# Attention kernel in two layers: value products, maxima, relative pieces and bulk transfers placed anew within a group

## The edit

Four things change together. The value products of a chunk, four heads for each half of the queries, stand in the third steps of heads 0 and 2 in place of 1 and 2, and the accumulated result is copied out by halves. The maxima are placed by an account of what each step costs TensorE and VectorE, in units 1 to 29 (before: 4 to 31, by weights), and the last turn stands at the end of its own group. The q and k projections stand three units sooner, the relative pieces four to five, the reciprocals one later, and `norm` and `proj` four later. The transfers into `qm` and `km` are issued at the end of the group before, and the saves and placings are spread over more units.

```diff
     return out
+def fixed_work(at):
+    pe = [PE_STEP if k < 2 else PE_VALUES * len(VALUES_AT.get(u % HPG, ())) for u in range(UNITS) for k in range(3)]
+    dve = [DVE_AT.get((u, k), 0) for u in range(UNITS) for k in range(3)]
+    for n in range(3 * UNITS):
+        for kind, arg in at[n // 3][n % 3]:
+            pe[n] += PE_TIME[kind]
+            dve[n] += DVE_TIME.get((kind, arg), DVE_TIME.get(kind, 0))
+    return pe, dve
+def place_pieces(at):
+    rest = max_pieces()
+    pe, dve = fixed_work(at)
+    first, last = 3 * MAX_UNIT, 3 * LAST_MAX + 3
+    own_pe, own_dve = (sum(time[kind] for kind, _ in rest) for time in (PE_TIME, DVE_TIME))
+    rate = (sum(dve[first:last]) + own_dve) / (sum(pe[first:last]) + own_pe)
+    out = [[list(step) for step in unit] for unit in at]
+    t = work = 0.0
+    for n in range(first, last):
+        t, work = t + pe[n], work + dve[n]
+        coming = pe[n + 1] if n + 1 < last else 0
+        room = 2 + (n % 3 == 2)
+        while rest and (rest[0][0] == "turn" or n == last - 1 or room and work + 0.35 < rate * (t + coming)):
+            kind, arg = rest.pop(0)
+            room -= kind == "max"
+            out[n // 3][n % 3].append((kind, arg))
+            t, work = t + PE_TIME[kind], work + DVE_TIME[kind]
+    return out
 def round_pieces(s):
     at = [[[], [], []] for _ in range(UNITS)]
-    places = {**V_AT, **QK_AT, **{(10 + 2 * n, 2): ("norm", n) for n in range(2)}}
+    places = {**V_AT, **QK_AT, **{(14 + 2 * n, 2): ("norm", n) for n in range(2)}}
     if s % GPI == 0:
-        places.update({(14 + n, 0): ("proj", n) for n in range(3)})
+        places.update({(18 + n, 1): ("proj", n) for n in range(3)})
     if s % GPI == 1:
-        places.update({(2 + 2 * n, 2): ("xt", n) for n in range(4)})
-        places.update({(10, 1): ("gn", 0), (13, 1): ("gn", 1)})
-    places[0, 1] = ("turn", HPG - 1)
+        places.update({(3 + 2 * n, 2): ("xt", n) for n in range(4)})
+        places.update({(10, 1): ("gn", 0), (12, 1): ("gn", 1)})
+    places[UNITS - 1, 2] = ("turn", HPG - 1)
     for (u, step), piece in places.items():
         at[u][step].append(piece)
-
-    rest = max_pieces()
-    steps = [(u, k, (1 if k < 2 else 1.3 * (u % HPG in (1, 2))) + sum(SHARE[kind] for kind, _ in at[u][k]))
-             for u in range(MAX_UNIT, UNITS) for k in range(3)]
-    total, left = len(rest), sum(weight for _, _, weight in steps)
-    every = total / left
-    due = 0
-    for u, k, weight in steps:
-        due += weight * every
-        while rest and total - len(rest) < due - 0.2:
-            at[u][k].append(rest.pop(0))
-    at[UNITS - 1][2] += rest
-    return at
-
-
-MAX_UNIT = 4
-SUMS_AT, REC_AT = (4, 0), (8, 0)
+    return place_pieces(at)
+MAX_UNIT, LAST_MAX = 1, 30
+SUMS_AT, REC_AT = (5, 0), (9, 0)
+VALUES_AT = {0: (0,), 2: (1,)}
+COPY_AT = {1: 0, 3: 1}
+PE_STEP, PE_VALUES = 0.24, 1.25
+PE_TIME = {"max": 0.24, "turn": 0.12, "rel": 2.0, "qk": 0.95, "q2": 0, "v": 0.95, "vt": 0.8, "norm": 0.25, "proj": 1.9, "xt": 0.6, "gn": 0.4}
+DVE_TIME = {"max": 0.7, "turn": 0.28, "rel": 0.92, ("qk", 1): 1.4, "q2": 1.9, "vt": 0.85, "norm": 0.7, "proj": 0.7, "xt": 1.4, ("gn", 0): 0.8, ("gn", 1): 1.2}
+DVE_AT = {**{(u, 0): 0.7 for u in COPY_AT}, (7, 0): 0.8}
 V_AT = {(1, 2): ("v", 0), (3, 1): ("vt", 0)}
-QK_AT = {(17, 0): ("qk", 0), (18, 0): ("qk", 1), (21, 2): ("q2", 0),
-         (24, 0): ("rel", 0), (26, 0): ("rel", 1), (28, 0): ("rel", 2), (30, 0): ("rel", 3)}
-
-SHARE = {"qk": 0, "v": 1, "q2": 0, "vt": 0, "rel": -1, "turn": 0, "norm": 0, "proj": 0, "xt": -1, "gn": -1}
+QK_AT = {(14, 0): ("qk", 0), (15, 0): ("qk", 1), (17, 2): ("q2", 0),
+         (19, 2): ("rel", 0), (21, 0): ("rel", 1), (23, 0): ("rel", 2), (25, 0): ("rel", 3)}
 BODY = [round_pieces(s) for s in range(GPR)]
 FIRST_IMAGE = [(0, ("xt", n)) for n in range(4)] + [(0, ("gn", 0)), (0, ("gn", 1))]
 BEFORE_TABLES = len(FIRST_IMAGE) + 2
 FIRST = (FIRST_IMAGE + [(0, piece) for piece in QK_AT.values()]
          + [(0, piece) for piece in V_AT.values()] + [(1, piece) for piece in QK_AT.values()]
-         + [(0, piece) for piece in max_pieces()])
+         + [(0, piece) for piece in max_pieces() + [("turn", HPG - 1)]])
 LAST = [("norm", n) for n in range(2)] + [("proj", n) for n in range(3)]
 FIRST_NO = {}
...
             def load_tab(layer):
                 sp.dma_start(tab[:], w_tab[:, 2 * layer:2 * layer + 2]).then_inc(tab_loaded, 16)
-            def place_m(j, half):
-
-                if half == 0:
-                    sp.dma_start(qm[0:HD, j, :].bitcast(F32), qk_a[j:GC:HPG, :]).then_inc(m_placed[j], 16)
-                    sp.dma_start(km[0:HD, j, :].bitcast(F32), qk_a[GC + j:P:HPG, :]).then_inc(m_placed[j], 16)
-                else:
-                    sp.dma_start(qm[M_W:M_W + W, j, :].bitcast(F32), rel_a[0][j:P:HPG, :]).then_inc(m_placed[j], 16)
-                    sp.dma_start(qm[M_H:M_H + H, j, :].bitcast(F32), rel_a[1][j:P:HPG, :]).then_inc(m_placed[j], 16)
+            def place_m(j):
+                sp.dma_start(qm[0:HD, j, :].bitcast(F32), qk_a[j:GC:HPG, :]).then_inc(m_placed[j], 16)
+                sp.dma_start(km[0:HD, j, :].bitcast(F32), qk_a[GC + j:P:HPG, :]).then_inc(m_placed[j], 16)
+                sp.dma_start(qm[M_W:M_W + W, j, :].bitcast(F32), rel_a[0][j:P:HPG, :]).then_inc(m_placed[j], 16)
+                sp.dma_start(qm[M_H:M_H + H, j, :].bitcast(F32), rel_a[1][j:P:HPG, :]).then_inc(m_placed[j], 16)
             def save_qk(n):
...
             def place_w(p, j):
                 sp.dma_start(qs[p][WROW:P, j, :].bitcast(F32), d_w[:, :, j].rearrange("a w t -> (a w) t")).then_inc(s_placed, 16)
-            def place_h(p, done):
-
-                sp.wait_ge(h_saved, 16 * 2 * (done + 1))
+            def place_h(p):
                 sp.dma_start(qs[p][HROW:HROW + 2 * KH, :, :].bitcast(F32), d_h[p, 0].rearrange("a h j t -> (a h) j t")).then_inc(s_placed, 16)
             def place_max(j, p, turn_no, i):
...
             sp.wait_ge(pool_set, POOL_STACKS)
             read(sp, FIRST_NO[0, ("rel", 3)], 0)
             for j in range(HPG):
-                place_m(j, 0)
-                place_m(j, 1)
+                place_m(j)
             sp.wait_ge(qkb_ready, 1)
             for n in range(3):
                 save_qk(n)
...
             sp.wait_ge(w_saved, 16 * 2)
             for j in range(HPG):
                 place_w(0, j)
-            place_h(0, 0)
-            for j in range(HPG - 1):
+            sp.wait_ge(h_saved, 16 * 2)
+            place_h(0)
+            sp.wait_ge(qkb_ready, 2)
+            for j in range(HPG):
                 place_max(j, 0, FIRST_NO[0, ("turn", j)], 0)
+                place_m(j)
             with sp.Fori(0, ROUNDS) as i:
                 for s in range(GPR):
                     group, p = i * GPR + s, (s + 1) % 2
-                    place_max(HPG - 1, s % 2, BODY_NO[s, ("turn", HPG - 1)], i)
-                    place_m(0, 0)
-                    sp.wait_ge(qkb_ready, group + 2)
-                    place_m(0, 1)
                     for u in range(UNITS):
-                        c, j = u // HPG, u % HPG
-                        if u < 22 and u not in (13, 17, 21):
+                        if u in (4, 6, 7, 9, 10, 12, 14, 15, 18, 20, 21):
                             sp.wait_ge(scores_ready, i * (GPR * UNITS * 2) + 2 * (s * UNITS + u) + 2)
-                        if u < 2 * (HPG - 1):
-                            place_m(1 + u // 2, u % 2)
-                        if u in (6, 7, 8):
-                            save_qk(u - 6)
+                        if u == 0:
+                            sp.wait_ge(s_placed, 16 * N_S * (group + 1))
+                        if u == 2:
+                            sp.wait_ge(qkb_ready, group + 2)
+                        if u in (0, 2, 4):
+                            save_qk(u // 2)
+                        if u in (6, 7):
+                            save_w(u - 6)
                         if u in (9, 10):
-                            save_w(u - 9)
+                            save_h(p, u - 9)
                         if u == 11:
-                            save_h(p, 0)
-                        if u == 12:
-                            save_h(p, 1)
-                        if u == 13:
                             sp.wait_ge(qk_saved, 16 * N_QK * (group + 2))
-                        if u in (13, 15):
-                            place_k(p, u - 13)
-                        if u in (14, 16):
-                            place_q(p, u - 14)
+                        if u in (11, 14):
+                            place_k(p, 2 * (u == 14))
+                        if u in (12, 15):
+                            place_q(p, 2 * (u == 15))
                         if u == 17:
                             sp.wait_ge(w_saved, 16 * 2 * (group + 2))
-                        if u in (17, 18, 19, 20):
-                            place_w(p, u - 17)
-                        if u == 21:
-                            place_h(p, group + 1)
```

(56 more changed lines are left out.)

## The computation

```python
qkv = x.reshape(N, HW, C) @ w_qkv + b_qkv            # HW = 1024, C = 192
attn = jnp.einsum('bqd,bkd->bqk', q, k) * scale
bias_h = jnp.einsum('nhwc,hkc->nhwk', q4, r_h)
bias_w = jnp.einsum('nhwc,wkc->nhwk', q4, r_w)
attn = attn + bias_h[..., :, None] + bias_w[..., None, :]
attn = jax.nn.softmax(attn, axis=-1)
out = jnp.einsum('bqk,bkd->bqd', attn, v)
...
x = x + attention(_gn(x), ...)                       # twice
```

## Where the time went without the edit

| | us |
|---|---|
| median of 3 runs | 4131.34 (4117.11 to 4141.47) |
| the profiled execution's own time | 4118.12 |
| its span | 4116.4 |
| TensorE busy (PE) | 3734.8 (91%) |
| VectorE busy (DVE) | 2720.2 (66%) |
| ScalarE busy (ACT) | 1977.5 (48%) |
| mean share of the 16 DMA engines in 3500 us of the loop | 0.48 |
| mean granted TensorE clock | 0.914 of full |

### One profiled run, no edit

How to read it: one execution, slowest core, us unless ns; L and a number is a source line. 1 busy time by engine, 2 the same in 40 slices (tenths; PEclk the granted TensorE clock), 3 DMA queues, 4 the chain that set the end, 5 groups by cost and what they waited for, 6 DMA issues and landing times.

```text
span 4116.4 us, 77932 instructions
## 1 busy us (share of the span) xinstructions
PE 3734.8 (91%) x24531; PEld 1961.5 (48%) x24531; DVE 2720.2 (66%) x4762; ACT 1977.5 (48%) x3423; POOL 404.4 (10%) x195
## 2 busy tenths in 40 slices
PE   3999899989999999999999999999999999999998
PEld 1444445445444454545445454444545444444544
DVE  4766676666667676766667667666676666667665
ACT  0245454554545445544545554445454554545444
POOL 3010011000100010011000100010011001100100
PEclk7799999999999999998989999999898999999998
DMA  4444554355445543544355445444554355345543
GB/s 121 100 115 105 144 126 114 95 135 138 104 110 132 123 121 101 144 122 116 99 131 140 102 116 133 122 114 108 142 129 110 97 148 134 94 121 136 126 103 99
DMA packets 201346, 491.04 MB, mean 119 GB/s; under 512 B 60828, under 2 KB 101812, under 8 KB 191092
## 3 DMA queue, kind: packets, MB, share of 16 engines
q1 hardware_dynamic: 159984, 438.91, 41.7%
q10 hardware_dynamic: 40908, 46.49, 5.1%
HBM read 202.86 MB, written 193.97 MB: 96 GB/s over the span
## 4 chain that ended last, share of the span: by engine, by line
PE 58%; DVE 18%; DMA 11%; issue 6%; ACT 4%; ACTq 2%; SPq 1%; DVEq 0%; POOL 0%; POOLq 0%
PE ps_u L960 14%; PE ps_m L924 13%; DVE mx L701 11%; PE ps_s L950 10%; PE ps_m L916 10%; DMA rsum<-rec_b 4%; PE ps_m L882 4%; DMA qs<-d_h 4%; PE ps_m L979 2%; DVE rel_b L696 2%; ACT rel_a L541 2%; PE ps_m L891 2%; DMA sums<-att 2%; ACT probs L588 1%; PE ps_m L965 1%
## 5 line engine op out<-in xcount | busy, mean ns | idle before, releaser
L588 ACT ACTIVATE probs<-ps_s 128x512 f32<-128x512 f32 x3072 | 1730.8, 597 | 1547.4 <-PE ps_s L950 1023.9
L701 DVE TENSOR_REDUCE mx<-ps_m 128x1 f32<-128x512 f32 x3136 | 1983.6, 681 | 316.6 <-PE ps_m L924 309.0
L924 PE MATMUL ps_m<-km,qm 80*128 80x512 f32 x3136 | 1476.8, 483 | 118.0 <-DVE rel_b L696 57.5
L950 PE MATMUL ps_s<-qs,ks 128*128 128x512 f32 x3072 | 1296.3, 440 | 76.4 <-ACT probs L588 41.7
L924 PEld LDWEIGHTS ps_m<-km,qm 80*128 80x128 f32 x3136 | 621.7, 201 | 995.9 <-DVE mx L701 365.0
L960 PE MATMUL ps_u<-probs,vv 128*32 128x512 f32 x6176 | 901.2, 658 | 26.7 <-DVE att L797 26.2
L950 PEld LDWEIGHTS ps_s<-qs,ks 128*128 128x128 f32 x3072 | 606.0, 202 | 279.4 <-ACT probs L588 120.2
L696 DVE TENSOR_TENSOR rel_b<-ps_m,rel_a 128x512 fp32r<-128x512 f32 x200 | 179.5, 899 | 469.1 <-ACT rel_a L541 469.1
L916 PE MATMUL ps_m<-qx,tab 128*128 128x32 bf16 x9600 | 429.0, 206 | 26.8 <-POOL qx L498 26.6
L916 PEld LDWEIGHTS ps_m<-qx,tab 128*128 128x128 bf16 x9600 | 404.1, 107 | 94.2 <-issue 60.6
L496 POOL TENSOR_TENSOR rel_b<-qk,qx 64x1024 f32<-64x1024 f32 x50 | 121.1, 2423 | 2541.4 <-DVE qx L676 2507.8
(11 more groups left out here) (84 smaller groups left out, 1074.0 us busy)
## 6 DMA issues: line engine op xcount, KB each, us to landing
qm<-rel_a SPq DMA_DIRECT2D x392, 128.0 KB, 4.1
qs<-d_w SPq DMA_DIRECT2D x196, 256.0 KB
qs<-d_h ACTq DMA_DIRECT2D x1344, 32.0 KB
ks<-d_k SPq DMA_DIRECT2D x98, 384.0 KB
qs<-d_q SPq DMA_DIRECT2D x98, 384.0 KB
d_q<-qk_a SPq DMA_DIRECT2D x98, 256.0 KB, 4.4
d_k<-qk_a SPq DMA_DIRECT2D x98, 256.0 KB, 5.1
d_w<-rel_a SPq DMA_DIRECT2D x49, 512.0 KB, 5.1
```

The lines of the kernel that those rows point to most:

```text
L588: nc.scalar.activation(probs[:, unit % RING, HALF * step:HALF * step + HALF], ps_s[n % BANKS][:], ACT.Exp).then_inc(exp_done, 1)
L701: nc.vector.tensor_reduce(mx[:, j, n // 2, n % 2:n % 2 + 1], bank[no % BANKS][:], AX.X, ALU.max).then_inc(free[no % BANKS], 1)
L924: nc.tensor.matmul(dst[:], qm[0:M_ROWS, j, P * (n // 2):P * (n // 2) + P], km[0:M_ROWS, j, HALF * (n % 2):HALF * (n % 2) + HALF], start=Tr ...
L950: nc.tensor.matmul(ps_s[n % BANKS][:], ks[p][:, j, P * c:P * c + P], qs[p][:, j, cols], start=True, stop=True).then_inc(scores_ready, 1)
```

## Expected

TensorE was taken to set the pace, so only its idle time or granted clock could give time: 49 + 35 + 60 - 33 = 111 us, 4131 - 111 = 4020 us, with a range of 3900 to 4130.

## On the chip

Change in run time: +3.7%.

The changed kernel takes 4280.65 us (median of 4 runs, 4268.36 to 4292.77), the kernel before 4124.23 us on the same chip; the ratio is 1.0374, with a 95% interval of 1.032 to 1.0429.

What follows compares the result with a forecast made beforehand.

Steps and rivals of the forecast that it cites:

- The bound: Whole loop: TensorE sets the pace, busy 3238 of 3500 us; time falls only through its idle time or granted clock.
- The wait for the reciprocals' DMA: At the normalisation: moving it from two units behind the DMA's issue to five takes off all 49 us.
- The waits for maxima: TensorE's waits of 37 us for maxima and 34 us for their negative should halve, a gain of 35 us.
- The 58 us of waits for VectorE's work on the relative pieces: Behind the relative tails: these 58 us stay, since the pieces keep their spacing of about two units.
- The new waits: Relative work nearer to the q and k conversions, and maxima starting at unit 1, cost 33 us.
- The clock: Of 245 us lost to TensorE's granted clock, a quarter, 60 us, comes back for fewer holes.
- The other side: Denser middle costs a second 0.64-clock stretch in half of 48 groups, 164 us against 111, so 4184 us; slower: 0.14.

## Looking back

### Why the prediction was wrong

**Main cause.** The kernel is slower because the account (the new rule that places the row maxima by what each step costs TensorE and VectorE) places them badly, and not because of the other moves. With the maxima shared out evenly over units 1 to 30 and every other part of the change kept, the kernel takes 3984.97 us, 3.2% less than before (ratio 0.9676, 0.9641 to 0.9711); with the account's placement it takes 4280.65 us, 3.7% more. The account costs 296 us against even shares.

**How it costs.** Among the relative pieces (four pieces of 48 products of q with the position tables) TensorE's clock falls from full to half in all these kernels. The account puts 18 or 19 maxima into the five units with these pieces, 20 to 24, where even shares have 9 or 10. The clock then falls only a fifth more often, but it stays down for nearly twice as long: in units 19 to 22 it falls 70 times with the account and 58 times with even shares, for 12.0 and 6.4 us on the average. Over the whole kernel the time at half clock is 1165 us with the account and 633 us with even shares. These 532 us can be worth up to 266 us, and the two profiled spans differ by 289. With half of the maxima taken out of units 20 to 24 and put elsewhere, the falls last 6.8 us, the time at half clock is 729 us, and units 20 to 23 are 5.0 us shorter in each of the 48 groups, 239 us in all. The kernel gained only 116 us by it (4164.91 us), since units 12 to 15 and 28 to 31, which took most of these maxima, are 3.5 us longer.

**What stays open.** The other 180 us to the even shares are located, not isolated. The even shares have more maxima in units 1 to 11 (24 on the average, against 18 with the account and 19 with half of the maxima moved out) and so fewer in units 12 to 15 and 28 to 31; no run moved only those. Two more guesses gave no clear answer. With the maxima of each unit spread over its three steps the kernel took 4246.70 us, but 90 us of new waits behind the relative pieces came with it. With the surplus moved into the nearly bare units 15 to 18 it took 4171.67 us, no less than with the surplus elsewhere, but 58 us of new waits stand at unit 16. A third explanation falls: that the hole in TensorE's work ahead of the first relative piece holds the clock down. The hole stayed at 66 us in the loop when the time at half clock went from 1165 to 729 us; with the hole halved by filling units 15 to 18 from other places, the kernel took 4360.26 us.

**The bound.** That TensorE sets the pace and that time can fall only through its idle time or its clock was right, and so was the reading that VectorE, at 65%, does not bound the whole. The clock was the larger of the two, and it went the other way: TensorE's idle time fell by 27 us and its busy time grew by 180.

**The wait for the reciprocals' DMA.** 49 us were taken off because the normalisation now stands five units behind the transfer and not two; the wait fell from 49.2 to 7.1 us. Right.

**The waits for maxima.** 71 us of waits for maxima and their negative were to be halved; they fell to 34. Right: 37 us less, against 35. The 58 us of waits for VectorE's work on the relative pieces, said to stay, are 53 us now (35.5 and 17.2).

**The new waits.** 33 us were set against the gain. Two waits alone are larger. That for the last part of q grew, in the loop of 48 groups, from nothing to 65 us: 2 units instead of 2.3 lie between the q conversions and the first relative piece, and the account leaves these units nearly bare. With even shares it is 13 us. That for the next image's statistics grew from 2.2 to 26.2 us. TensorE's idle time fell by 27 us in all, where 49 + 35 - 33 = 51 were forecast.

**The clock: the step that failed.** The prediction took back a quarter of the 245 us that 3500 us of the loop lose to the clock, "for fewer holes". The holes did get fewer, and the mean clock between 500 and 4000 us fell from 0.93 to 0.87, a loss of 0.13 x 3500 = 455 us by the prediction's own sum: 210 us worse where 60 better were said. That sum is an upper bound, as it counts idle time and the slow strided products too; TensorE's busy time, whole span, grew by 180 us. The wrong premise was that fewer holes alone bring the clock back, whatever work is put among the relative pieces. The prediction had a row that spoke against it: the stretch of the first relative pieces stood at a clock of 0.64 with TensorE busy 17.94 of 19.00 us. About half of the time at half clock hangs on the form of the first two relative pieces. They read q with a stride of 64 bytes and take 2.9 us for 48 products of 32 columns, at full clock as at half; the contiguous ones take 1.37 us at full clock. Reading contiguously in all four, which computes another product of the same shape, took the time at half clock from 1165 to 494 us in the changed kernel and from 709 to 370 us in the kernel before, and brought the two from 156 to 70 us apart. So a large part of the clock's loss goes by those pieces and by how much other work stands among them, and this change put nine more maxima there than even shares do.

The Trainium skill, page "Advanced Engine Details and Errata", section "SBUF Cachelines", says that successive accesses that fall into different 16-byte lines of SBUF are penalised. The strided reads, 64 bytes apart, agree: 2.91 us against 1.37 for the same 48 products.

The Trainium skill, page "TensorE: Matmul & The Clock Gate", section "What's actually happening", says that the low clock is the default and that "activity releases the throttle". In one group of the changed kernel the profile calls TensorE busy for 19.63 of 21.20 us among the relative pieces, and the mean granted clock there is 0.70, so it was at half for 12.7 of them.

**The other side.** The prediction named the right way to the slower side, a denser middle that costs a second stretch at low clock in half of the groups, and priced it at 164 us against a gain of 111, so 4184 us. What came was not a second stretch but a longer first one, in the mean of all groups: 21.9 us at half clock a group, against 12.3. The loss to the clock was 210 us in the stretch of 3500, and the 60 us of clock gain within those 111 did not come either. The account's rule was not looked at: that it leaves steps bare and puts 7 and 5 maxima into units 20 and 22 could be read from its code and the costs it is given, before any run.

### What to carry to other kernels

Before work is moved into a stretch, read the granted clock of that stretch and find what runs when it falls. Here it fell among narrow strided products; filling holes did not bring it back, and the work placed beside these products ran at half speed and kept it there for longer. A placement by an account of engine time is only as good as the smoothness it yields; print how many pieces each unit and step gets and compare it with plain even shares, which here were worth 7% of the kernel. And when a change bundles several moves, time each by itself: here the other parts with evenly shared maxima gained 3%, and the account hid it.

### What was not expected of the hardware

- A matmul of 32 columns that reads its moving operand in steps of 64 bytes takes about 61 ns at full clock (2.91 us for 48) and hardly more at half (2.95 us for 48); contiguous ones take 28 ns at full clock (1.37 us for 48) and 31 ns where the clock is at half (1.51 us).
- In the kernel before, replacing strided reads by contiguous ones (a probe that computes another product) saved 154 us in these products themselves, but the kernel became 204 us faster (4117.76 to 3913.38 us); in the changed kernel it was 157 and 297 us (4280.65 to 3983.39). The time at half clock fell by 339 and by 671 us, and TensorE's busy time on all the other products fell too, by 86 and 205 us, while its idle time grew by 35 and 75.
- Crowding made TensorE's clock fall only somewhat more often, but each fall lasted longer: 70 falls of 12.0 us on the average in units 19 to 22 with the account, 58 of 6.4 us with even shares, 65 of 6.8 us with half of the maxima moved out.
- The same work for TensorE, placed evenly or by the account, took 3659.1 or 3915.0 us of busy time. The page of the evenly shared kernel:

```profile
span 3980.1 us, 77765 instructions
...
PE 3659.1 (92%) x24532; PEld 1984.1 (50%) x24532; DVE 2736.1 (69%) x4812; ACT 1991.3 (50%) x3423; POOL 403.6 (10%) x195
```
